# Running the second batch's attention and the first two feed chunks as joint units

## The chip, the cores and the metric

The kernel runs on one core of one Trainium2 chip. The metric is device time in microseconds (us), the median of the runs. Beside it there is a profile of one execution, from which all durations below are taken.

## The reference, cut to what matters

The program is a two-layer transformer on an input of 2 batches x 1024 tokens x 128 channels. Layer 0 (an RWKV block and a routed mixture of experts) is not touched. Layer 1 is an attention over 16 heads of width 8 and then a feed-forward sum over 8 dense experts:

```
qkh, vh = split(x @ qk_w.T + qk_b), split(x @ v_w.T + v_b)     # 16 heads of 8
probs = softmax(qkh qkh^T / sqrt(8) + hash mask)                # 1024 x 1024 per head
x = layernorm(x + probs vh)
out = sum over 8 experts of (silu(x @ Wg[e]) * (x @ Wu[e])) @ Wd[e]   # 128 -> 512 -> 128
x = layernorm(x + out)
```

The attention needs an exponential for each of 2 x 16 x 1024 x 1024 scores, and the feed needs a SiLU for each of 2048 x 8 x 512 hidden values. Both are functions of ScalarE (ACT).

## The kernel before

**Attention.** `attend` (L1675) goes through 8 groups G of four heads, four groups per batch. A group has 16 *units*: two halves of 512 query columns by eight tiles of 128 keys, so a batch has 64 units. One unit is: `scores` (L1855), four fp32r matmuls, one per head, each on 32 of the 128 rows of the PE array, into two slots of two PSUM banks each; two exponentials of 128x1024 on ACT (L1743), one for each slot; and `values` (L1881), eight fp32 matmuls on 32 columns each that add probabilities times values, with the denominator as an extra column, into a PSUM bank. There are three slots and four buffers of exponentials. TensorE (PE) runs the scores of unit u, then the values of unit u-2, then `aside(u)`: PE transposes for the output of the half just finished (`turn_out`, L1839) and for the q and k sides of the next group (L1483). VectorE (DVE) takes those results out of PSUM (L1766, L1755, L1758, L1475, L1479) and prepares the next group's sides (L1469, L1416 to L1428). Once per group, in `first_half`, it splits one expert's weights into a high and a low f16 part (`split`, L1770 and L1772), from a buffer that SP fills by three DMAs per expert (L1725, L1726).

**Feed.** `feed` (L1956) starts when all 128 units are done. The 2048 tokens are four *chunks* of 512; a chunk takes 32 *steps*, one for each expert and each 128 hidden units. A step is three f16 matmuls for the gate and three for the up part (L2217); a SiLU of 128x512 on ACT (L2119); the product on DVE (L2157); a copy to f16 on ACT (L2113, `high`); the remainder on DVE (L2150, `low`); and, two steps later (LAG = 2), three matmuls that add this step's share into the chunk's sum bank (L2203). Gate and up each have two PSUM banks that alternate. A chunk opens with one matmul (L2186) that puts the residual into its sum bank and closes with another (L2189). Normalizing the chunk's input (L2037 to L2057), its transposes (L2069) and the copies out of PSUM on ACT (L2032, L2033) are done during the chunk before; for chunks 0 and 1 the normalizing falls into the last attention group. Steps inside an expert pair run in a hardware loop (L2015).

Every engine executes its own instruction list in the order written here, and the lists meet only through semaphores. Between the two batches stands a conditional rescue path (L1511 on), which this data doesn't take.

Of the kernel before, what the change touches and what calls it, by code (L numbers as in the profile page):

```python
# [1430 lines left out]
def sides(nc, g, ctx):  # L1431
# [40 lines left out]

    def take_q(dve, G, half, ps):
        dve.wait_ge(q_turned, 2 * G + half + 1)
        nc.vector.tensor_copy(qT[:, G % 2, half * CH:(half + 1) * CH], ps).then_inc(qT_ready, 1)  # L1475
# [23 lines left out]
    stage.clear, stage.prepare, stage.take_q, stage.take_k = clear, prepare, take_q, take_k  # L1499
# [175 lines left out]
def attend(nc, g, a, m, ctx, pj, pr, rescued, following):  # L1675
# [18 lines left out]
    EXB = 4  # L1694

# [6 lines left out]
    slot = lambda n: pb[:, 2 * (n % SLOTS):2 * (n % SLOTS) + 2, :]  # L1702
    pv_bank = lambda half: pb[:, 6 + half, :]

# [5 lines left out]
    o_ready = sem("at_o_ready")  # L1710
# [23 lines left out]

    def scalar(act):
        for u in range(B * UPB):
            G, half, kt = of_unit(u)
            for pair in range(PAIRS):
                n = u * PAIRS + pair
                act.wait_ge(s_ready, 2 * (n + 1))  # L1740
                if pair == 0 and u >= EXB:
                    act.wait_ge(pv_done, u - EXB + 1)
                nc.scalar.activation(ex[:, u % EXB, 2 * pair:2 * pair + 2, :], slot(n), ACT.Exp).then_inc(exp_done, 1)  # L1743
# [4 lines left out]
            if G == NG - 1 and half == 0 and kt == 5:  # L1748
                following.take_x(act, 0, pv_bank(1))
# [12 lines left out]

    def vector(dve):
        def take_pv(G, half):
            dve.wait_ge(pv_done, G * UPG + (half + 1) * GT)
            nc.vector.tensor_copy(oT[:, half * CH:(half + 1) * CH], pv_bank(half)).then_inc(oT_ready, 1)  # L1766

# [13 lines left out]
        def first_half(G):  # L1781
            if G == 0:
                pj.stats(dve, 3)
                pj.norm(dve, 3)
                pj.take_qkv(dve, 2, 0, pv_bank(1))
                pj.take_qkv(dve, 2, 1, pv_bank(1))
            elif G != HG:
                take_pv(G - 1, 1)
                take_out(dve, G - 1, 1, pv_bank(1))
# [9 lines left out]
            if G < NG - 1:  # L1799
                pr.prepare(dve, G + 1)  # L1800
            else:
                following.norm_in_stats(dve, 0)
                following.norm_in(dve, 0)
            split(G)

        def second_half(G):
            take_pv(G, 0)
            take_out(dve, G, 0, pv_bank(0))
            if G < NG - 1:
                take_sides(G + 1)  # L1810
            else:
                following.norm_in_stats(dve, 1)
                following.low_x(dve, 0)
# [5 lines left out]
            if G == 2:  # L1819
                pj.bits_first(dve, 1)  # L1820
                pj.bits_last(dve, 1)

        for G in range(NG):
            first_half(G)
            second_half(G)
            if G == HG - 1:
                take_pv(G, 1)
                take_out(dve, G, 1, pv_bank(1))
                rescued.vector(dve)
        take_pv(NG - 1, 1)  # L1830

    def last_out(dve):
        take_out(dve, NG - 1, 1, pv_bank(1))

    def turn_out(pe, G, half):
        pe.wait_ge(oT_ready, HALVES * G + half + 1)
        for i in range(TPC):
            t = half * TPC + i
            last = nc.tensor.transpose(pv_bank(half)[:, i * P:(i + 1) * P], oT[:, t * P:(t + 1) * P], g.ident[:, :])  # L1839
        last.then_inc(o_turned, 1)  # L1840

    def tensor(pe):
        def scores(u):
            G, half, kt = of_unit(u)
            if kt == 0:
                pe.wait_ge(qT_ready, HALVES * G + half + 1)
            if half == 0 and kt % TPC == 0:
                pe.wait_ge(kT_ready, HALVES * G + kt // TPC + 1)
            if u >= 1:
                pe.wait_ge(exp_done, u * PAIRS - 1)  # L1850
            for pair in range(PAIRS):
                for i in range(2):
                    h = 2 * pair + i
                    part = slice(h * AUG, (h + 1) * AUG)
                    nc.tensor.matmul(slot(u * PAIRS + pair)[:, i, :], kT[part, G % 2, kt * P:(kt + 1) * P],  # L1855
                                     qT[part, G % 2, half * CH:(half + 1) * CH], start=True, stop=True).then_inc(s_ready, 1)

        def bank_free(G, half):
# [11 lines left out]
            if half == 1 and HG <= G < NG - 1:  # L1870
                pe.wait_ge(o_ready, HALVES * G)
            if half == 1 and G == NG - 1:
                pe.wait_ge(following.xh_ready, 1)

        def values(u):
# [4 lines left out]
            for h in range(HPG):  # L1880
                last = nc.tensor.matmul(pv_bank(half)[h * AUG:(h + 1) * AUG, :], va[:, G % 2, kt, h, :], ex[:, u % EXB, h, :],  # L1881
                                        start=(kt == 0), stop=(kt == GT - 1))
            last.then_inc(pv_done, 1)

        def aside(u):
            G, half, kt = of_unit(u)
            if half == 0 and kt == 3 and G not in (0, HG):
                turn_out(pe, G - 1, 1)
# [24 lines left out]
            if G == NG - 1 and half == 0 and kt == 5:  # L1913
                pe.wait_ge(o_ready, HALVES * G)
                following.turn_x(pe, 0, pv_bank(1))
            if half == 1 and kt == 3:
                turn_out(pe, G, 0)
            if half == 1 and G < NG - 1:
# [13 lines left out]
        for b in range(B):  # L1932
            for u in range(b * UPB, (b + 1) * UPB):
                scores(u)
                if u >= b * UPB + LAG:
                    values(u - LAG)
                aside(u)
            for u in range((b + 1) * UPB - LAG, (b + 1) * UPB):
                values(u)
            if b == 0:  # L1940
                turn_out(pe, HG - 1, 1)
                rescued.tensor(pe)

    def turn_last(pe):
        turn_out(pe, NG - 1, 1)
    stage.sync = sync
    stage.gpsimd = gpsimd
    stage.scalar = scalar
    stage.last_out = last_out
    stage.turn_last = turn_last  # L1950
    stage.vector = vector
    stage.tensor = tensor
    return stage


def feed(nc, g, a, m, ctx):  # L1956
# [10 lines left out]
    LAG = 2  # L1967
    STEPS = E * HC
    silu, h32, hh, hl, sums = m.silu, m.h32, m.hh, m.hl, m.sums
# [8 lines left out]
    pb = g.pb  # L1978
    gate_ps = lambda k: pb[:, 2 * (k % 2), :]
    up_ps = lambda k: pb[:, 2 * (k % 2) + 1, :]  # L1980
    sum_ps = lambda c: pb[:, 4 + c % 2, :]
# [7 lines left out]
    xT_ready = sem("fd_xT_ready")  # L1989
# [4 lines left out]
    silu_ready = sem("fd_silu_ready")  # L1994
    h_ready = sem("fd_h_ready")
# [5 lines left out]
    sums_turned = sem("fd_sums_turned")  # L2001
    out_vare_ready = sem("fd_out_vare_ready")
# [5 lines left out]
    def whole(eng, step, beside):  # L2008

        for c in range(NC):  # L2010
# [24 lines left out]
    def norm_stats(link, mv, of):  # L2035
        for i in range(TPC):
            last = nc.vector.bn_stats(stats[:, i, :], of[:, i * C:(i + 1) * C])  # L2037
        link(last)
        for i in range(TPC):
            last = nc.vector.bn_aggr(mv[:, i, :], stats[:, i, :])  # L2040
        link(last)

    def norm_in_stats(dve, c):
        link = chain(dve, dve_step, steps)
        b, t0, rows = c // CPB, (c % CPB) * TPC, slice(c * TPC, (c + 1) * TPC)
        zc = z[:, c % 2, :]
        link(nc.vector.tensor_tensor(  # L2047
            zc.rearrange("p (t g n) -> p t g n", t=TPC, g=HG),
            g.x0[:, rows, :].rearrange("p t (g n) -> p t g n", g=HG),
            g.ctx[:, b * HG:(b + 1) * HG, t0:t0 + TPC, :, :].rearrange("p g t h d -> p t g (h d)"), ALU.add))  # L2050
        norm_stats(link, mv_in, zc)
        nc.vector.tensor_scalar(vare[:, 0, :], mv_in[:, :, 1], LN_EPS, None, ALU.add).then_inc(in_vare_ready, 1)
# [8 lines left out]
    def low_x(dve, c):  # L2061
        dve.wait_ge(xh_ready, c + 1)
        nc.vector.tensor_tensor(g.xl[:, c * CH:(c + 1) * CH], xT[:, :], g.xh[:, c * CH:(c + 1) * CH],
                                ALU.subtract).then_inc(xl_ready, 1)
# [14 lines left out]
    def gpsimd(pool):  # L2079
# [15 lines left out]
        for c in range(NC):  # L2095
            if c >= 1:
                rsqrt_out(c - 1)
            if c < NC - 2:
                rsqrt_in(c + 2)
        rsqrt_out(NC - 1)  # L2100

    def scalar(act):
        def take_sums(c):
            act.wait_ge(summed, c + 1)
            if c >= 1:
                act.wait_ge(sums_turned, c)
            nc.scalar.activation(sums[:, :], sum_ps(c), ACT.Copy, scale=1.0 / W_SCALE).then_inc(sums_ready, 1)

        def high(n, k):

            act.wait_ge(h_ready, n + 1)
            wait(act, added, n - 2)
            nc.scalar.activation(hh[:, k, :], h32[:, k % 2, :], ACT.Copy).then_inc(hh_ready, 1)  # L2113

        def step(c, e, k):
            n = c * STEPS + e * HC + k
            act.wait_ge(gate_ready, n + 1)
            wait(act, h_ready, n - 1)
            nc.scalar.activation(silu[:, k % 2, :], gate_ps(k), ACT.Silu, scale=1.0 / W_SCALE).then_inc(silu_ready, 1)  # L2119
            if not (isinstance(n, int) and n == 0):  # L2120
                high(n - 1, (k - 1) % HC)
            if c >= 1 and isinstance(e, int) and e == 0 and k == LAG:
                take_sums(c - 1)

# [298 lines left out]
```

## Time and profile before

| | |
|---|---|
| median of 3 runs | 853.82 us (848.96 to 853.94) |
| the profiled execution | 851.56 us, its span 850.0 us, mean granted clock 0.968 |
| busy share of the span | PE 89%, ACT 72%, DVE 63%, POOL 8% |
| first batch's attention | 323.9 to 456.5 us |
| second batch's attention | 456.5 to 582.2 us |
| feed, 128 steps | 582.2 to 841.9 us |
| last normalization and store | 841.9 to 850.0 us |

Times of instructions are given in us from the start of the span. A matmul's busy time has its latency in it, so consecutive matmuls overlap; their true pace is the distance between their starts. The same holds for ACT: consecutive activations overlap a little. A line number is that of the kernel before.

### The profile page before, as it was taken

Reading aid. Unit: us, or ns where it says so; the run is one execution under the profiler, and the core shown is the slowest. Engines: PE = TensorE matmul, PEld = TensorE weight load, DVE = VectorE, ACT = ScalarE, POOL = GpSimd, SP = SyncE. Lnnn points to the kernel's source line nnn. Section 1 sums busy time; section 2 is a strip of 40 time slices with the busy share of each in tenths; the row PEclk is TensorE's granted clock in tenths of the full one; section 3 lists DMA queues with packets and bytes.
Section 4 is the critical chain, followed back from the end, with each engine's and each line's share of the span. In section 5 each row is a group of like instructions: output and inputs, shape, how many; then the busy total and the mean of one; then the engine's idle time right before and its main releaser. Section 6 shows DMA issues by size and latency. Waiting matters only on the chain.

```text
span 850.0 us, 15240 instructions
## 1 busy us (share of the span) xinstructions
PE 757.6 (89%) x5339; PEld 380.7 (45%) x5339; DVE 532.3 (63%) x1147; ACT 608.5 (72%) x957; POOL 64.6 (8%) x79
## 2 busy tenths in 40 slices
PE   5587868999999898989996989989999999999996
PEld 2365556777776663222222222223444444444442
DVE  4777876777978975443643134235767677776675
ACT  5644546788887866999996999997565555555553
POOL 2533220100101001000000000000000000000000
PEclk9879979999999999999997999999999999999999
DMA  7100000000000002100111010000000000000000
GB/s 238 51 1 1 0 8 1 2 2 2 2 2 2 2 2 76 38 17 22 38 39 39 1 39 1 1 1 1 1 0 2 0 13 1 0 13 1 0 13 13
DMA packets 18107, 14.49 MB, mean 17 GB/s; under 512 B 1093, under 2 KB 14840, under 8 KB 18040
## 3 DMA queue, kind: packets, MB, share of 16 engines
q1 hardware_dynamic: 18040, 13.60, 5.2%
q8 instruction: 42, 0.69, 0.3%
q14 instruction: 25, 0.20, 0.1%
HBM read 12.55 MB, written 1.05 MB: 16 GB/s over the span
## 4 chain that ended last, share of the span: by engine, by line
PE 33%; ACT 14%; issue 10%; DVE 3%; POOL 0%; DVEq 0%; POOLq 0%; ACTq 0%
ACT ex_scores L1743 14%; PE pb L2217 13%; PE pb L2203 7%; PE pb L1881 6%; PE pb L1855 3%; PE pb L1483 2%; DVE fd_hl L2150 1%; PE pb L1839 1%; PE pb L1374 1%; DVE fd_stats L2037 0%; ACT ex_scores L2119 0%; DVE moe L2142 0%; DVE moe L2047 0%; DVE w1l L1772 0%; PE pb L2069 0%
## 5 line engine op out<-in xcount | busy, mean ns | idle before, releaser
L1743 ACT ACTIVATE ex_scores<-pb 128x1024 f32<-128x1024 f32 x256 | 239.1, 1062 | 19.7 <-PE pb L1855 17.6
L2119 ACT ACTIVATE ex_scores<-pb 128x512 f32<-128x512 f32 x128 | 76.4, 597 | 107.2 <-PE pb L2217 107.2
L1881 PE MATMUL pb<-ex_scores,va 128*32 128x512 f32 x1024 | 138.5, 615 | 0.4 <-ACT ex_scores L1743 0.4
L2157 DVE SCALAR_TENSOR_TENSOR ex_scores<-pb,ex_scores 128x512 f32<-128x512 f32 x128 | 88.5, 692 | 74.3 <-PE pb L2217 61.3
L949 ACT ACTIVATE h<-pb,cols 128x512 f32<-128x512 f32 x128 | 89.6, 700 | 34.3 <-issue 17.4
L967 DVE TENSOR_TENSOR hl<-h,hh 128x512 f16<-128x512 f32 x128 | 87.4, 706 | 31.4 <-ACT hh L950 30.4
L2217 PE MATMUL pb<-xh,w1h 128*128 128x512 f16 x256 | 97.0, 379 | 0.0
L2217 PE MATMUL pb<-xl,w1h 128*128 128x512 f16 x256 | 97.0, 379 | 0.0
L2217 PE MATMUL pb<-xh,w1l 128*128 128x512 f16 x256 | 97.0, 379 | 0.0
L1855 PE MATMUL pb<-qT,kT 32*128 32x512 f32 x512 | 66.4, 507 | 29.0 <-ACT ex_scores L1743 21.6
L924 PE MATMUL pb<-w0h,hh 128*128 128x128 f16 x512 | 88.6, 221 | 2.2 <-DVE hl L967 2.2
L950 ACT ACTIVATE hh<-pb,cols 128x512 f16<-128x512 f32 x128 | 90.1, 704 | 0.0
L924 PE MATMUL pb<-w0h,hl 128*128 128x128 f16 x512 | 88.7, 221 | 0.0
L924 PE MATMUL pb<-w0l,hh 128*128 128x128 f16 x512 | 88.6, 221 | 0.0
L2150 DVE TENSOR_TENSOR fd_hl<-ex_scores,fd_hh 128x512 f16<-128x512 f32 x128 | 87.3, 682 | 0.1
L2113 ACT ACTIVATE fd_hh<-ex_scores 128x512 f16<-128x512 f32 x128 | 79.6, 622 | 0.9 <-DVE ex_scores L2157 0.9
L1855 PEld LDWEIGHTS pb<-qT,kT 32*128 32x128 f32 x512 | 25.4, 186 | 107.1 <-ACT ex_scores L1743 82.4
L924 PEld LDWEIGHTS pb<-w0h,hh 128*128 128x128 f16 x512 | 50.5, 99 | 5.5 <-DVE hl L967 2.7
L924 PEld LDWEIGHTS pb<-w0l,hh 128*128 128x128 f16 x512 | 50.5, 99 | 3.0
L2203 PE MATMUL pb<-fd_hh,w1h 128*128 128x512 f16 x128 | 48.7, 380 | 3.5 <-DVE fd_hl L2150 3.1
L924 PEld LDWEIGHTS pb<-w0h,hl 128*128 128x128 f16 x512 | 50.5, 99 | 0.0
L911 PE MATMUL pb<-xh,w0h 128*128 128x512 f16 x128 | 49.1, 383 | 0.3 <-issue 0.3
(266 smaller groups left out, 1078.2 us busy)
## 6 DMA issues: line engine op xcount, KB each, us to landing
raw<-in_L_ffn_w_dram SPq DMA_DIRECT2D x16, 256.0 KB, 5.9
at_raw<-in_L_ffn_Wg_dram SPq DMA_DIRECT2D x8, 256.0 KB, 2.6
at_raw<-in_L_ffn_Wu_dram SPq DMA_DIRECT2D x8, 256.0 KB, 3.0
at_raw<-in_L_ffn_Wd_dram SPq DMA_DIRECT2D x8, 256.0 KB, 3.5
x<-in_L_attn_x_dram SPq DMA_DIRECT2D x4, 256.0 KB, 2.9
out_dram<-moe SPq DMA_DIRECT2D x4, 256.0 KB, 2.3
w_v<-in_L_attn_W_value_dram SPq DMA_DIRECT2D x1, 256.0 KB, 4.4
w_k<-in_L_attn_W_key_dram SPq DMA_DIRECT2D x1, 256.0 KB, 3.9
```

The lines of the kernel that those rows point to most:

```text
L924: last = nc.tensor.matmul(out_bank(q)[:, tok], lhs[:, q % 2, k, tok], rhs[:, e, w2], start=(k == 0 and j == 0), stop=(k == HC - 1 and j == 2))
L949: nc.scalar.activation(h32[:, k, :], hid_bank(k), ACT.Relu, scale=1.0 / W_SCALE, bias=b1)
L950: nc.scalar.activation(hh[:, q % 2, k, :], hid_bank(k), ACT.Relu, scale=1.0 / W_SCALE, bias=b1).then_inc(hh_ready, 1)
L967: nc.vector.tensor_tensor(hl[:, q % 2, k, :], h32[:, k, :], hh[:, q % 2, k, :], ALU.subtract).then_inc(hl_ready, 1)
L1743: nc.scalar.activation(ex[:, u % EXB, 2 * pair:2 * pair + 2, :], slot(n), ACT.Exp).then_inc(exp_done, 1)
L1855: nc.tensor.matmul(slot(u * PAIRS + pair)[:, i, :], kT[part, G % 2, kt * P:(kt + 1) * P], qT[part, G % 2, half * CH:(half + 1) * CH], star ...
L1881: last = nc.tensor.matmul(pv_bank(half)[h * AUG:(h + 1) * AUG, :], va[:, G % 2, kt, h, :], ex[:, u % EXB, h, :], start=(kt == 0), stop=(kt ...
L2113: nc.scalar.activation(hh[:, k, :], h32[:, k % 2, :], ACT.Copy).then_inc(hh_ready, 1)
L2150: nc.vector.tensor_tensor(hl[:, k, :], h32[:, k % 2, :], hh[:, k, :], ALU.subtract).then_inc(hl_ready, 1)
L2157: nc.vector.scalar_tensor_tensor(out=h32[:, k % 2, :], in0=up_ps(k), scalar=1.0 / W_SCALE, in1=silu[:, k % 2, :], op0=ALU.mult, op1=ALU.mu ...
L2203: last = nc.tensor.matmul(sum_ps(c), w[:, bass.ds(e, 1), wd], h[:, k, :], start=False, stop=False, skip_group_check=True)
L2217: last = nc.tensor.matmul(ps, lhs[:, bass.ds(e, 1), w], rhs[:, x], start=(i == 0), stop=(i == 2))
```

## The change

The second batch's 64 units are no longer run alone. In unit w of that batch (w = 0 to 63), from w = 3 on, PE also runs feed step n = w - 3, so that 61 of the 64 steps of chunks 0 and 1 lie inside the attention. Steps 61 to 63 and chunks 2 and 3 follow afterwards, as before.

The PSUM banks are shared out anew for this stretch: two slots of scores instead of three, bank 6 for the values, and banks 4, 5 and 7 for gate, up and sums. The transposes of the asides go into the gate bank once its SiLU has read it. Score pairs are issued one at a time. Only the order on ACT and PE of a joint unit is quoted whole, that of DVE only in part (it does `product`, the asides' copies, `low`, parts of `prepare`, and the normalizing of chunks 0 to 2 at fixed units).

```diff
+    JOINT_SLOTS = 2
+    JOINT_EXB = 3
+    BEGIN = 3
+    JOINT_STEPS = UPB - BEGIN
...
+    gate_ps, up_ps = following.joint_gate, following.joint_up
+    joint_pv = pb[:, 6, :]
+    side_ps = gate_ps
...
+    def exponential(act, u, pair):
+        n = u * PAIRS + pair
+        act.wait_ge(s_ready, 2 * (n + 1))
...
+        nc.scalar.activation(ex_of(u)[:, 2 * pair:2 * pair + 2, :], slot(n), ACT.Exp).then_inc(exp_done, 1)
...
+    def joint_scalar(act):
+        for w in range(UPB):
+            n = w - BEGIN - 1
+            exponential(act, UPB + w, 0)
+            if n >= 0:
+                following.silu_of(act, n, n % HC, gate_ps)
+            if n == following.STEPS + following.LAG - 1:
+                following.take_sums(act, 0)
+            exponential(act, UPB + w, 1)
+            if n >= 1:
+                following.high(act, n - 1, (n - 1) % HC)
+        following.silu_of(act, JOINT_STEPS - 1, (JOINT_STEPS - 1) % HC, gate_ps)
+        following.high(act, JOINT_STEPS - 2, (JOINT_STEPS - 2) % HC)
...
+    def silu_of(act, n, k, ps):
+        act.wait_ge(gate_ready, n + 1)
+        wait(act, h_ready, n - 1)
+        nc.scalar.activation(silu[:, k % 2, :], ps, ACT.Silu, scale=1.0 / W_SCALE).then_inc(silu_ready, 1)
...
+    def joint_tensor(pe):
+        def next_scores(u, pair):
+            if u == UPB:
+                pe.wait_ge(exp_done, UPB * PAIRS)
+            else:
+                pe.wait_ge(exp_done, u * PAIRS + pair - 1)
+            scores(pe, u, pair)
...
+        next_scores(UPB, 0)
+        next_scores(UPB, 1)
+        for w in range(UPB):
+            n = w - BEGIN
+            G, at = HG + w // UPG, w % UPG
+            if w < UPB - 1:
+                next_scores(UPB + w + 1, 0)
+            if w >= 1:
+                joint_values(UPB + w - 1)
+            if at == 1 and w > 1:
+                side_free(n - 1)
+                turn_out(pe, G - 1, 1, side_ps)
...
+            if w == 2:
+                pe.wait_ge(o_ready, HALVES * HG)
+                following.turn_x(pe, 0, side_ps)
...
+            if w < UPB - 1:
+                next_scores(UPB + w + 1, 1)
+            if n >= following.LAG:
+                following.joint_add(pe, n - following.LAG)
+            if n < 0:
+                continue
...
+            if n >= 1:
+                pe.wait_ge(following.silu_ready, n)
+            following.gate(pe, n, gate_ps)
+            if n >= 1:
+                pe.wait_ge(following.h_ready, n)
+            following.up(pe, n, up_ps)
```

DVE splits two experts per group of the first batch instead of one per group of both, and the feed's lag between a step and its addition grows from two steps to three:

```diff
-            split(G)
+            pr.prepare(dve, G + 1)
+            split(2 * G)
...
         def second_half(G):
...
+            take_sides(G + 1)
...
+            split(2 * G + 1)
...
-    LAG = 2
-    STEPS = E * HC
+    stage.LAG = LAG = 3
+    stage.STEPS = STEPS = E * HC
+    FIRST_WHOLE = CPB
```

Chunk 0's normalizing moves from the last attention group to the first joint units; for chunks 0, 1 and 2 the copies of the turned input out of PSUM (`copy_x`, `high_x`) go from ACT to DVE, and chunk 0's sums are turned and normalized inside the joint stretch. In the part that is left of the feed, `turn_last` (the last half's transposes) stands behind step 61:

```diff
+        for n in range(before.JOINT_STEPS, FIRST_WHOLE * STEPS):
+            step(n // STEPS, n % STEPS // HC, n % HC)
+            if n == before.JOINT_STEPS:
+                before.turn_last(pe)
```

## Rows read from the trace of the kernel before

**Rows 1.** Busy time of each engine by stretch: second batch's attention.
```profile
core 0: us, PE busy (x) PEld busy (x) DVE busy (x) ACT busy (x) POOL busy (x), PEclk, DMA share, GB/s
456.50:582.20 125.70, 110.07 (x848) 31.85 (x848) 40.70 (x102) 121.21 (x131) 2.40 (x2) 0.95 0.04 14
```

**Rows 2.** Page, costliest groups: busy, mean ns | idle before, releaser.
```profile
L1743 ACT ACTIVATE ex_scores<-pb 128x1024 f32<-128x1024 f32 x256 | 239.1, 1062 | 19.7 <-PE pb L1855 17.6
L2119 ACT ACTIVATE ex_scores<-pb 128x512 f32<-128x512 f32 x128 | 76.4, 597 | 107.2 <-PE pb L2217 107.2
```

**Rows 3.** Timeline of PE, 446 to 450: start, duration, line, shape, count.
```profile
446.12 1.07 PE L1881 MATMUL pb<-ex_scores,va 128*32 128x512 f32 x8
447.12 0.66 PE L1483 MATMUL pb<-ident,ks 128*128 128x128 f32 x4
447.70 0.51 PE L1855 MATMUL pb<-qT,kT 32*128 32x512 f32 x4
448.14 1.07 PE L1881 MATMUL pb<-ex_scores,va 128*32 128x512 f32 x8
```

**Rows 4.** Timeline of PE in the feed: ten matmuls on; steps 61 and 65; chunk 2's opening.
```profile
648.68 0.38 PE L2217 MATMUL pb<-xl,w1h 128*128 128x512 f16 x1
...
650.84 0.38 PE L2217 MATMUL pb<-xh,w1h 128*128 128x512 f16 x1
...
704.20 0.38 PE L2217 MATMUL pb<-xh,w1h 128*128 128x512 f16 x1
...
713.03 0.38 PE L2217 MATMUL pb<-xh,w1h 128*128 128x512 f16 x1
...
715.19 0.38 PE L2186 MATMUL pb<-xh,fd_eye 128*128 128x512 f16 x1
```

**Rows 5.** Groups by line, ACT: every table load of the span.
```profile
L271 ACT ACT_TABLE_LOAD x1 | 1.3, 1283 | 0.8 <-PEq L2410 0.8
L2119 ACT ACT_TABLE_LOAD x1 | 1.3, 1283 | 0.0
```

**Rows 6.** Timeline of ACT where the attention ends and the feed begins.
```profile
575.59 5.61 ACT L1743 ACTIVATE ex_scores<-pb 128x1024 f32<-128x1024 f32 x6
581.22 1.28 ACT L2119 ACT_TABLE_LOAD   x1
583.33 0.60 ACT L2119 ACTIVATE ex_scores<-pb 128x512 f32<-128x512 f32 x1 [0.82 <-PE pb L2217]
```

**Rows 7.** Timeline of ACT in the feed: a SiLU and the copy behind it.
```profile
622.50 0.61 ACT L2119 ACTIVATE ex_scores<-pb 128x512 f32<-128x512 f32 x1
622.97 0.64 ACT L2113 ACTIVATE fd_hh<-ex_scores 128x512 f16<-128x512 f32 x1
```

**Rows 8.** Timeline of DVE, first batch: `take_pv` and `take_out`, groups 2 and 3.
```profile
424.20 0.69 DVE L1766 COPY x<-pb 128x512 f32<-128x512 f32 x1
427.07 0.26 DVE L1755 RECIPROCAL at_rden<-pb 128x16 f32<-128x16 f32 x1 [2.18 <-PE pb L1839]
...
451.71 0.69 DVE L1766 COPY x<-pb 128x512 f32<-128x512 f32 x1 [1.19 <-PE pb L1881]
```

**Rows 9.** Timeline of DVE: the two instructions of a `split`.
```profile
433.05 0.95 DVE L1770 TENSOR_SCALAR w1h<-at_raw 128x1536 f16<-128x1536 f32 x1
434.04 1.76 DVE L1772 SCALAR_TENSOR_TENSOR w1l<-at_raw,w1h 128x1536 f16<-128x1536 f32 x1
```

**Rows 10.** Timeline of ACT and PE at the second batch's start.
```profile
457.37 5.81 ACT L1743 ACTIVATE ex_scores<-pb 128x1024 f32<-128x1024 f32 x6 [7.17 <-PE pb L1855]
...
461.12 1.94 PE L1881 MATMUL pb<-ex_scores,va 128*32 128x512 f32 x8
```

**Rows 11.** Timeline of DVE: normalizing chunk 0, first and last instruction group.
```profile
556.01 0.68 DVE L2047 TENSOR_TENSOR moe<-x,ctx 128x512 f32<-128x512 f32 x1
...
559.37 1.11 DVE L2057 TENSOR_SCALAR x<-moe,fd_mv_in,fd_rs 128x128 f32<-128x128 f32 x4 [1.15 <-POOL fd_rs L2087]
```

**Rows 12.** Busy time by stretch, layer 0, where PE often pauses; columns as in rows 1.
```profile
100.00:150.00 50.00, 39.61 (x281) 28.64 (x281) 36.74 (x87) 25.12 (x46) 4.99 (x8) 0.86 0.01 4
```

More of the change, by code:

```diff
@@ L1733, in gpsimd @@
         pj.hash_root(pool, 1)
+    def exponential(act, u, pair):
+        n = u * PAIRS + pair
+        act.wait_ge(s_ready, 2 * (n + 1))
+        if pair == 0 and u == UPB:
+            act.wait_ge(pv_done, UPB)
+        elif pair == 0 and u < UPB and u >= EXB:
+            act.wait_ge(pv_done, u - EXB + 1)
+        elif pair == 0 and u >= UPB + JOINT_EXB:
+            act.wait_ge(pv_done, u - JOINT_EXB + 1)
+        nc.scalar.activation(ex_of(u)[:, 2 * pair:2 * pair + 2, :], slot(n), ACT.Exp).then_inc(exp_done, 1)
     def scalar(act):
-        for u in range(B * UPB):
-            G, half, kt = of_unit(u)
+        for u in range(UPB):
             for pair in range(PAIRS):
[L1739 to L1743, printed above, removed]
+                exponential(act, u, pair)
             if u == 1:
@@ L1821, in second_half @@
                 pj.bits_last(dve, 1)
-        for G in range(NG):
+            split(2 * G + 1)
+        for G in range(HG):
             first_half(G)
             second_half(G)
[L1826 to L1835, printed above, removed]
+        take_pv(dve, HG - 1, 1, pv_bank(1))
@@ L1869, in bank_free, with early_values @@
                 pe.wait_ge(pj.n1_ready, 2)
[L1870 to L1875, printed above, removed]
+        def early_values(u):
             G, half, kt = of_unit(u)
@@ L1879, in values @@
                 bank_free(G, half)
[L1880 to L1883, printed above, removed]
+            values(pe, u, pv_bank(half))
         def aside(u):
             G, half, kt = of_unit(u)
-            if half == 0 and kt == 3 and G not in (0, HG):
-                turn_out(pe, G - 1, 1)
+            if half == 0 and kt == 3 and G != 0:
+                turn_out(pe, G - 1, 1, pv_bank(1))
             if G == 0 and half == 0:
@@ L1930, in aside @@
                     pr.turn_k(pe, G + 1, 1, pv_bank(0))
[L1932 to L1942, printed above, removed]
+        for u in range(UPB):
+            both_scores(u)
+            if u >= LAG:
+                early_values(u - LAG)
+            aside(u)
@@ L2094, in gpsimd @@
         rsqrt_in(1)
[L2095 to L2113, printed above, removed]
+        rsqrt_out(0)
@@ L2115, in step, with high, scalar @@
+    def high(act, n, k):
+        act.wait_ge(h_ready, n + 1)
+        wait(act, added, n - LAG)
+        nc.scalar.activation(hh[:, k, :], h32[:, k % 2, :], ACT.Copy).then_inc(hh_ready, 1)
+    def scalar(act, before):
         def step(c, e, k):
             n = c * STEPS + e * HC + k
[L2117 to L2121, printed above, removed]
@@ L2159, in step @@
-            if not (isinstance(n, int) and n == 0):
-                low(n - 1, (k - 1) % HC)
-        def beside(c, part):
-            if part == 0 and c == 0:
-                before.last_out(dve)
-            if part == 0 and c >= 1:
-                norm_out_stats(c - 1)
+            product(dve, n, k, up_ps(k))
+            low(dve, n - 1, (k - 1) % HC)
+        def beside(c, part):
+            if part == 0 and c == FIRST_WHOLE:
+                norm_in_stats(dve, c + 1)
+            if part == 1:
+                stats_out(dve, c - 1)
+                spread_out(dve, c - 1)
@@ L2167, in beside @@
             if part == 1 and c < NC - 1:
                 norm_in(dve, c + 1)
-            if part == 2 and c >= 1:
-                norm_out(c - 1)
-            if part == 2 and c < NC - 1:
+            if part == 2:
+                norm_out(dve, c - 1)
+            if part == 3 and c < NC - 1:
                 low_x(dve, c + 1)
-            if part == 3 and c < NC - 2:
-                norm_in_stats(dve, c + 2)
+        for n in range(before.JOINT_STEPS, FIRST_WHOLE * STEPS):
+            step(n // STEPS, n % STEPS // HC, n % HC)
+            if n == before.JOINT_STEPS:
+                before.last_out(dve)
@@ new lines, in vector, with half_products @@
+        low(dve, NC * STEPS - 1, HC - 1)
+        stats_out(dve, NC - 1)
+        spread_out(dve, NC - 1)
+        norm_out(dve, NC - 1)
+    def half_products(pe, c, e, k, ps, lo, done):
+        x = slice(c * CH, (c + 1) * CH)
+        w = slice(lo + k * P, lo + (k + 1) * P)
+        for i, (lhs, rhs) in enumerate(((g.w1h, g.xh), (g.w1h, g.xl), (g.w1l, g.xh))):
+            last = nc.tensor.matmul(ps, lhs[:, bass.ds(e, 1), w], rhs[:, x], start=(i == 0), stop=(i == 2))
+        last.then_inc(done, 1)
@@ new lines, in begin, with end, add @@
+    def begin(pe, c, before):
+        if c == 1:
+            pe.wait_ge(sums_ready, 1)
+        if c == FIRST_WHOLE:
+            pe.wait_ge(before.o_ready, NG * (T // CH))
+        nc.tensor.matmul(sum_ps(c), eye[:, :], g.xh[:, c * CH:(c + 1) * CH], start=True, stop=False, skip_group_check=True)
+    def end(pe, c):
+        nc.tensor.matmul(sum_ps(c), eye[:, :], g.xl[:, c * CH:(c + 1) * CH], start=False, stop=True,
+                         skip_group_check=True).then_inc(summed, 1)
+    def add(pe, c, e, k, n):
+        pe.wait_ge(hl_ready, n + 1)
+        wd = slice(2 * H + k * P, 2 * H + (k + 1) * P)
+        for w, h in ((g.w1h, hh), (g.w1h, hl), (g.w1l, hh)):
+            last = nc.tensor.matmul(sum_ps(c), w[:, bass.ds(e, 1), wd], h[:, k, :], start=False, stop=False,
+                                    skip_group_check=True)
+        last.then_inc(added, 1)
@@ L2213, in step @@
-            wait(pe, h_ready, n - 1)
-            for ps, lo, done in ((gate_ps(k), 0, gate_ready), (up_ps(k), H, up_ready)):
-                w = slice(lo + k * P, lo + (k + 1) * P)
-                for i, (lhs, rhs) in enumerate(((g.w1h, g.xh), (g.w1h, g.xl), (g.w1l, g.xh))):
-                    last = nc.tensor.matmul(ps, lhs[:, bass.ds(e, 1), w], rhs[:, x], start=(i == 0), stop=(i == 2))
-                last.then_inc(done, 1)
+            pe.wait_ge(silu_ready, n - 1)
+            pe.wait_ge(h_ready, n - 1)
@@ L2230, in tensor @@
-        pe.wait_ge(eye_ready, 2)
-        pe.wait_ge(xl_ready, 1)
-        begin(0)
+                add(pe, c - 1, E - 1, k - LAG + HC, n - LAG)
+                if k == LAG - 1:
+                    end(pe, c - 1)
+                    begin(pe, c, before)
+            else:
+                add(pe, c, e - 1, k - LAG + HC, n - LAG)
         def beside(c, part):
-            if part == 0 and c == 0:
-                before.turn_last(pe)
-            if part == 0 and c >= 1:
-                turn_sums(c - 1)
+            if part == 1:
+                turn_sums(pe, c - 1, sum_ps(c - 1))
@@ L2239, in beside @@
             if part == 2 and c < NC - 1:
                 turn_x(pe, c + 1, turn_ps)
+        for n in range(before.JOINT_STEPS, FIRST_WHOLE * STEPS):
+            step(n // STEPS, n % STEPS // HC, n % HC)
+            if n == before.JOINT_STEPS:
+                before.turn_last(pe)
         whole(pe, step, beside)
         for k in range(HC - LAG, HC):
-            add(NC - 1, E - 1, k, NC * STEPS - HC + k)
-        end(NC - 1)
-        turn_sums(NC - 1)
+            add(pe, NC - 1, E - 1, k, NC * STEPS - HC + k)
```

429 lines of the change are left out of this document (304 added, 125 removed).

## The prediction

> **What bounds the kernel now.** I read the busy time by stretch first, then the page's groups with their idle times, then the timelines of single engines. In the second batch's attention ACT is busy 121.21 of 125.70 us [rows 1]; its exponentials there are what everything waits for. In the feed it is the other way round: ACT stood idle 107.2 us before its SiLUs, all of it put down to PE's gate matmuls [rows 2]. So one stretch is bound by ACT with PE at ease, the next by PE with ACT at ease, and the change lays half of the second beside the first. What that is worth is read from what one unit and one step cost each engine.
>
> PE: eight value matmuls take 1.00 us to the next start (446.12 to 447.12), four transposes 0.58, four score matmuls 0.44 [rows 3]. Ten f16 matmuls lie between 648.68 and 650.84, 0.216 us each [rows 4], so a step's nine take 1.94 us. The four score matmuls together take what two f16 ones would: they run side by side on their 32 rows. ACT: six exponentials end 5.61 us after the first starts [rows 6]; with 1.06 for the last [rows 2] that is (5.61 - 1.06) / 5 = 0.91 from one to the next. SiLU to copy is 0.47 [rows 7].
>
> **The row that decides.** The whole span has two loads of ACT's function table, 1283 ns each: one at the start and one on the line of the SiLU [rows 5]. The second stands between the last exponential and the first SiLU [rows 6]; none stands between exponentials and copies. So whatever table holds the exponential does not hold the SiLU. Before, the two functions met once. In a joint unit ACT's order is exponential, SiLU, exponential, copy: one load ahead of the SiLU and one ahead of the second exponential, if the SiLU's table doesn't hold the exponential either (rival 1). SiLUs 0 to 59 cost 60 x 2 loads and SiLU 60 one more: 121 where there was one.
>
> The Trainium skill, "ScalarE: Activation LUTs", section "Table sets: the hidden batching unit", has the rule that this change goes against: batch activations by set, not by function. By that rule, the two loads per unit belong into the sum, and the trace agrees as far as it goes, with one load at its one meeting of the two.
>
> **A joint unit, on ACT.** The load began 0.02 us after the last exponential's end (575.59 + 5.61 = 581.20, against 581.22) [rows 6], so a load doesn't overlap what is before it. From one second exponential to the next: 0.91 to the copy, 0.47 to the next unit's first exponential, 1.06 until that ends, 0.02, load 1.28, SiLU 0.60, 0.02, load 1.28: 5.64 us. What lies between a load's end and the next activation no row isolates: the one load is followed by 0.82 us of idle, put down to the gate matmul [rows 6]. The bounds are 0 and 0.82. I take 0.03 after each, near zero because that idle has a named cause; that makes **5.70 us per unit**, and the ends make 5.64 and 7.28.
>
> **The same unit, on PE.** Score pairs are now issued apart. One pair costs between 0.22 and 0.44, as the four ran side by side; I take 0.44, since taking two of four away shortens nothing that runs in parallel. Then 0.44 + 1.00 + 0.44 + 1.94 = 3.82, and 23 asides of 0.58 spread over 64 units add 0.21 on average: 4.0 against ACT's 5.70. DVE has two operations of 0.7 and asides, under 4. So ACT bounds the unit if no wait joins the engines into a longer ring. The ring to check: second score pair waits for the second exponential's end (1.06 after its start); then 0.44, addition 0.65, gate 0.65 and some 0.25 of latency: gate done at 3.05, while ACT's first load ends at 0.91 + 0.47 + 1.06 + 0.02 + 1.28 = 3.74. The SiLU finds its gate ready with 0.7 us to spare. The asides lie ahead of the second score pair, in PE's idle time, and their copies on DVE end before the gate needs the bank. The one shared gate bank, two slots and three exponential buffers therefore cost nothing under the loads; without them (rival 1) PE would be the cover's limit.
>
> **The start.** Four more `split`s of 0.95 + 1.76 = 2.71 us [rows 9] fall into DVE's second halves of the first batch, ahead of `take_pv`. Their DMAs are issued a half group earlier each, and nothing else is queued on SP; at no cost. POOL, 2.40 of 125.70 us busy [rows 1], takes the same inverse roots in another order; at no cost either, as long as it stays idle. In group 2 `take_pv` ends at 424.89 and the transposes for which DVE waits are done at about 427.0 after starting some 0.7 earlier [rows 8]: 1.4 of the 2.71 is covered, 1.3 shows. At the batch's end 1.19 is covered [rows 8], 1.5 shows. Groups 0 and 1: covered by waits, bound 0 to 2. Sum 2.8. The first joint exponential is then at 457.37 + 2.8 = 460.2 [rows 10]. Unit 2's first exponential ends four paces and one duration later, at 464.9; scores and values bring PE to 466.3, where it turns chunk 0, whose normalizing (4.48 us from 556.01 to 560.48 [rows 11], begun at 459.8) is done at 464.2. Transposes to 466.9, three copies on DVE at 0.69 plus latency to 469.1, gate 0.65 + 0.2 to 470.0, SiLU 0.6, load 1.28: the second exponential of unit 4 starts at about 472. In this stretch the change still hides nothing and adds no load.
>
> **The sum.** From unit 4 to unit 63 are 59 x 5.70 = 336 us: 808.3. That exponential ends at 809.4, the last values take 1.0, and step 61 starts at 810.4. Before, step 61 started at 704.20: step 65 is the last one ahead of chunk 2's opening [rows 4], and the four steps back from it lead there. From there to the span's end were 145.8 us. Added: PE waits in `turn_last` behind step 61 for DVE, which first does product 60, `low`, `high_x` and `take_pv`, about 2. Taken off: the longer lag spares some of the feed's small waits for the low part, about 2, bounds 0 and 5. Span 956.2; with the 1.56 us that lie around the span in the profiled execution, 957.8, against its 851.56. The median, 853.82, lies 2.3 higher; I forecast **959 us**, 12% slower.
>
> **Rivals.** (1) *One table serves both.* The SiLU's table might hold the exponential too; no row shows an exponential after a SiLU. Then only one load is left and PE bounds: 470 + 59 x 3.82 + 19 x 0.58 + 1.5 = 708 for step 61, 3.7 later than before: about **857**, no change to be measured; with score pairs at 0.22, 13 less: 844. It decides at the second exponential of unit 4. For it: nothing but the gap in the rows. Chance 0.05. This also says that the plan gains little: an attention unit and a step cost 125.7 / 64 = 1.96 [rows 1] and about 2.0 now, and 3.82 and asides together.
> (2) *A switch is dearer than its load.* If the engine really idles 0.82 after each load, the unit is 7.28: 59 x 1.58 = 93 more, **1052**. Against: that idle ends with the gate matmul. Chance 0.06. The same page, section "What ACT_TABLE_LOAD costs", adds a drain of about 1.38 us to each switch, 2.66 in all; by that figure the time would be some 1115 (an estimate). The trace disagrees ahead of the load, where 0.02 us pass, and can't tell behind it.
> (3) *TensorE falls to its lower clock.* PE would be busy some 4.0 of 5.70, 70%; where it was busy 39.61 of 50 the granted clock was 0.86, so part of that stretch ran at 1.2 GHz [rows 12]. At the second batch's start, after a pause, eight value matmuls took 1.94 rather than 1.07 [rows 10]. If half of the units ran so, the ring through the gate would be 1.06 + 2 x 1.74 + 0.25 = 4.8 instead of 3.05, and the SiLU 1.05 late: 30 x 1.05 = 32, **991**; all of it at half clock, PE itself 7.6 per unit: 1071. For the full clock: the pauses are under 2 us each. Chance 0.07, most of it near the first figure.
>
> **The numbers.** The forecast, 0.82; rivals 0.05, 0.06, 0.07. The forecast's own range: no gap after loads (-4), no start delays (-3), more from the lag (-3), against some gap (0.2 each is 24) or a few slow-clock stretches: 947 to 985. Taking in the nearer half of rival 3, 945 to 1000 holds 8 in 10. A measurement here can tell about 1% from no change. Faster by over 1%: 0.02 (rival 1 with cheap score pairs); within 1%: 0.03; slower: 0.95.
>
> **What would show it.** Right: some 122 table loads on ACT between 468 and 811, exponentials in the joint stretch a mean of 2.85 us apart, PE waiting for ACT ahead of the second score pair, PE's busy share in the stretch well under that of the feed. Wrong: one or two loads in all (rival 1); idle on ACT behind each load with no releaser (rival 2); a granted clock under 0.95 through the stretch, with SiLUs waiting for gate matmuls (rival 3).

## The result: 962.7 us, 12.9% slower

The changed kernel takes 962.71 us in the median (961.59 to 965.67), against 853.88: a ratio of 1.1288 (95% interval 1.1248 to 1.1327). Its profiled execution took 965.67 us, its span 964.2. The forecast was 959 us, from one mechanism: the exponential and the SiLU are in different function tables of ACT, and the joint units alternate them.

In the page's groups of the changed kernel the 61 + 60 table loads stand behind the 128 SiLUs and the exponentials, where [rows 5] had one.

```profile
L1776 ACT ACTIVATE ex_scores<-pb 128x1024 f32<-128x1024 f32 x256 | 250.0, 1038 | 25.0 <-PE pb L1956 23.2
...
L2361 ACT ACTIVATE ex_scores<-pb 128x512 f32<-128x512 f32 x128 | 76.4, 597 | 60.5 <-PE pb L2429 59.8
...
L2361 ACT ACT_TABLE_LOAD x61 | 78.3, 1283 | 1.1
L1776 ACT ACT_TABLE_LOAD x60 | 77.0, 1283 | 1.0
```

Busy time by stretch of the changed kernel (start of the joint stretch, the stretch from the first SiLU load on, the rest), columns as in [rows 1]:

```profile
core 0: us, PE busy (x) PEld busy (x) DVE busy (x) ACT busy (x) POOL busy (x), PEclk, DMA share, GB/s
456.50:473.00 16.50, 11.46 (x54) 3.58 (x54) 5.58 (x19) 8.77 (x9) 1.03 (x1) 0.59 0.01 3
473.00:818.00 345.00, 272.07 (x1350) 93.41 (x1352) 116.89 (x234) 336.73 (x361) 3.02 (x3) 0.94 0.01 1
818.00:960.00 142.00, 137.05 (x645) 62.27 (x637) 100.69 (x194) 79.86 (x143) 4.05 (x4) 0.99 0.02 4
```

ACT is busy 98% of the joint stretch, and 121 loads of 1.283 us, 155 us, are nearly half of that. The unit below (timeline of ACT) is what [rows 6] and [rows 7] were put together to: 5.68 us from one load to the next of its kind, where the prediction had 5.70.

```profile
640.48 1.28 ACT L1776 ACT_TABLE_LOAD   x1
641.77 1.02 ACT L1776 ACTIVATE ex_scores<-pb 128x1024 f32<-128x1024 f32 x1
642.70 0.62 ACT L2367 ACTIVATE fd_hh<-ex_scores 128x512 f16<-128x512 f32 x1
643.21 1.02 ACT L1776 ACTIVATE ex_scores<-pb 128x1024 f32<-128x1024 f32 x1
644.25 1.28 ACT L2361 ACT_TABLE_LOAD   x1
645.54 0.60 ACT L2361 ACTIVATE ex_scores<-pb 128x512 f32<-128x512 f32 x1
646.16 1.28 ACT L1776 ACT_TABLE_LOAD   x1
```

A load waits for what is before it (643.21 + 1.02, then 644.25), and the next activation starts 0.01 us behind it (640.48 + 1.28, then 641.77). On PE, in the same kernel's timeline of all engines, the second score pair (648.53) waits for ACT, and PE idles 1.71 us ahead of it:

```profile
645.33 0.50 PE L1956 MATMUL pb<-qT,kT 32*128 32x512 f32 x2
...
645.76 1.06 PE L1962 MATMUL pb<-ex_scores,va 128*32 128x512 f32 x8
...
648.53 0.50 PE L1956 MATMUL pb<-qT,kT 32*128 32x512 f32 x2 [1.71 <-ACT ex_scores L1776]
...
648.96 0.39 PE L2449 MATMUL pb<-fd_hh,w1h 128*128 128x512 f16 x1
```

### The profile page after: what moved, and what is told of

The parts are those of the page before. It is cut to its first block, busy times and chain, and to the rows that moved or that the text cites. A ratio compares the mean times of both kernels' runs of the same rounds, so it can differ in the third digit from the quotient of the medians.

```text
span 964.2 us, 14812 instructions
## 1 busy us (share of the span) xinstructions
PE 811.2 (84%) x5339; PEld 392.0 (41%) x5339; DVE 540.5 (56%) x1154; ACT 764.4 (79%) x1071; POOL 64.3 (7%) x79
## 4 chain that ended last, share of the span: by engine, by line
ACT 29%; PE 21%; issue 13%; DVE 3%; POOLq 0%; POOL 0%; ACTq 0%; DVEq 0%
ACT ex_scores L1776 16%; PE pb L2429 8%; ACT L1776 7%; PE pb L2449 5%; ACT L2361 3%; PE pb L1962 3%; PE pb L1956 3%; ACT fd_hh L2367 3%; PE pb L1505 1%; DVE w1l L1822 1%; PE pb L1374 1%; PE pb L1944 0%; ACT ex_scores L2361 0%; DVE w1h L1820 0%; DVE x L1815 0%
## 5 line engine op out<-in xcount | busy, mean ns | idle before, releaser
L1776 ACT ACTIVATE ex_scores<-pb 128x1024 f32<-128x1024 f32 x256 | 250.0, 1038 | 25.0 <-PE pb L1956 23.2
L1956 PE MATMUL pb<-qT,kT 32*128 32x512 f32 x512 | 98.8, 515 | 90.0 <-ACT ex_scores L1776 83.2
L1956 PEld LDWEIGHTS pb<-qT,kT 32*128 32x128 f32 x512 | 36.8, 188 | 197.0 <-ACT ex_scores L1776 157.5
L2429 PE MATMUL pb<-xh,w1h 128*128 128x512 f16 x256 | 103.3, 403 | 0.3 <-issue 0.2
L2429 PE MATMUL pb<-xl,w1h 128*128 128x512 f16 x256 | 102.7, 401 | 0.0
L2429 PE MATMUL pb<-xh,w1l 128*128 128x512 f16 x256 | 101.9, 398 | 0.0
L2449 PE MATMUL pb<-fd_hh,w1l 128*128 128x512 f16 x128 | 51.1, 399 | 0.0
```

The costliest lines, as they stand in the source:

```text
L1776: nc.scalar.activation(ex_of(u)[:, 2 * pair:2 * pair + 2, :], slot(n), ACT.Exp).then_inc(exp_done, 1)
L2429: last = nc.tensor.matmul(ps, lhs[:, bass.ds(e, 1), w], rhs[:, x], start=(i == 0), stop=(i == 2))
L2449: last = nc.tensor.matmul(sum_ps(c), w[:, bass.ds(e, 1), wd], h[:, k, :], start=False, stop=False, skip_group_check=True)
```

## The experiments

All ratios are to the kernel before, run on the same chip.

**1. The loads taken away, all else kept.** SiLU becomes Tanh, which needs no other table than the exponential's.

```diff
-        nc.scalar.activation(silu[:, k % 2, :], ps, ACT.Silu, scale=1.0 / W_SCALE).then_inc(silu_ready, 1)
+        nc.scalar.activation(silu[:, k % 2, :], ps, ACT.Tanh, scale=1.0 / W_SCALE).then_inc(silu_ready, 1)
```

> The changed kernel with ACT's SiLU replaced by Tanh, a function that layer 0 uses beside the exponential without a table load; the output is therefore not the SiLU's. Everything else (order, banks, waits, lengths) stays. Theory (the 121 table loads are the whole price): one load in all, the joint unit is bound by TensorE at 3.82 plus 0.2 of asides plus 0.1 of changes between matmul shapes, 4.1 us; 60 x (5.76 - 4.1) = 99 us less than 963: 860 us (850 to 870). Rival (the shared gate bank, two score slots and the order by pairs tie the engines into a ring that is slow without any load): stays over 900 us, with SiLU waiting for gate or PE for score slots.

Measured: 865.49 us, ratio 1.0167 (1.0137 to 1.0198), and one load in the whole span. 97 us of the 109 are gone with the loads and nothing else: a Tanh takes the SiLU's 0.597 us. PE's timeline in this kernel, a unit without an aside:

```profile
602.50 0.50 PE L1956 MATMUL pb<-qT,kT 32*128 32x512 f32 x2
602.93 1.07 PE L1962 MATMUL pb<-ex_scores,va 128*32 128x512 f32 x8
603.93 0.50 PE L1956 MATMUL pb<-qT,kT 32*128 32x512 f32 x2
604.36 0.39 PE L2449 MATMUL pb<-fd_hh,w1h 128*128 128x512 f16 x1
...
606.40 0.50 PE L1956 MATMUL pb<-qT,kT 32*128 32x512 f32 x2
```

The unit takes 3.90 us (602.50 to 606.40), without a pause on PE; one with an aside takes 4.49, and the mean from unit 4 on is 4.09. So PE bounds it, as rival 1's sum had it (3.82 and 0.21, so 4.03). A pair of scores takes 0.43, no less than all four did [rows 3]. What is left, 12 us over the kernel before, says that the change, as it stands, isn't worth its costs even without the loads.

**2. Half of the loads.**

```diff
-        nc.scalar.activation(silu[:, k % 2, :], ps, ACT.Silu, scale=1.0 / W_SCALE).then_inc(silu_ready, 1)
+        nc.scalar.activation(silu[:, k % 2, :], ps, ACT.Tanh if joint and n % 2 == 0 else ACT.Silu, scale=1.0 / W_SCALE).then_inc(silu_ready, 1)
```

> The changed kernel with Tanh in the even steps of the joint stretch and SiLU in the odd ones (so the output is not the reference's): half of the loads. Theory: a unit with SiLU takes about 5.7 us and one with Tanh 4.1 where the two don't overlap across units, 4.9 in the mean: 963 - 60 x 0.8 = 911 us; where ACT can run ahead by its two slots some of a load hides behind PE, down to (5.7 + 2.8) / 2 = 4.25 per unit, 873 us. I expect 905. Rival (one load or the mere presence of the second function is what costs, not their number): within 10 us of 860 or of 963.

Measured: 895.01 us, ratio 1.0502 (1.0467 to 1.0537), with 31 + 30 loads. Neither end of the rival, and under the 905 expected: from one first exponential to the next, units with SiLU mostly took 5.69 us and those with Tanh 3.49, less than the 3.90 of experiment 1. A long and a short one together take 9.2, less than 5.68 + 3.90, so part of the loads hides where they are not in every unit. Half of them cost 30 of the 97 us: the price grows with their number, but not in proportion.

**3. The same switches in the other kernel.** The kernel before, with its copy to f16 made an Exp.

```diff
-            nc.scalar.activation(hh[:, k, :], h32[:, k % 2, :], ACT.Copy).then_inc(hh_ready, 1)
+            nc.scalar.activation(hh[:, k, :], h32[:, k % 2, :], ACT.Exp, scale=0.001).then_inc(hh_ready, 1)
```

> The kernel before with the feed's copy to f16 computed as Exp (of a thousandth of the product, so its output isn't the reference's) instead of Copy: two table loads in each of the 128 steps, none added elsewhere. Theory (a switch costs its load of 1.28 us and nothing behind it): a step becomes 0.60 + 0.02 + 1.28 + 0.01 + 0.62 + 0.02 + 1.28 + 0.01 = 3.84 instead of 2.03, 128 x 1.81 = 232 us more: 1085 us. Rival (a switch costs 2.66 us, load and drain, wherever the engine has not drained already): 6.6 us per step, 1440 us.

Measured: 1091.15 us in two runs, ratio 1.2796 (1.2729 to 1.2862), 127 loads on each of the two lines. The timeline of ACT in its feed:

```profile
699.10 1.28 ACT L2119 ACT_TABLE_LOAD   x1
700.39 0.60 ACT L2119 ACTIVATE ex_scores<-pb 128x512 f32<-128x512 f32 x1
701.01 1.28 ACT L2113 ACT_TABLE_LOAD   x1
702.30 0.63 ACT L2113 ACTIVATE fd_hh<-ex_scores 128x512 f16<-128x512 f32 x1
702.95 1.28 ACT L2119 ACT_TABLE_LOAD   x1
```

3.85 us a step, as the loads and activations add up (3.84). So the loads cost the same without joint units, and nothing comes behind one. The drain that the Trainium skill, "ScalarE: Activation LUTs", section "What ACT_TABLE_LOAD costs", adds to each switch is not in this trace: by its 2.66 us the step would have been some 6.5 (an estimate).

**4. An exact joint stretch without switches.** SiLU from Tanh, with one more product on DVE: gate/2 x (tanh(gate/2) + 1).

```diff
+        nc.scalar.activation(silu[:, k % 2, :], ps, ACT.Tanh, scale=0.5 / W_SCALE).then_inc(silu_ready, 1)
...
+        nc.vector.scalar_tensor_tensor(out=silu[:, k % 2, :], in0=silu[:, k % 2, :], scalar=1.0, in1=gate,
+                                       op0=ALU.add, op1=ALU.mult).then_inc(gate_used, 1)
```

> The changed kernel, exact: in the joint stretch SiLU is made from Tanh of half the gate on ACT and one more product on DVE ((t + 1) x gate, then x up with half the factor); from step 61 on the real SiLU. Two loads in all. Theory: DVE gets 0.69 us more per unit, 2.8 of 4.1, which hides; as with Tanh alone, 860 us (850 to 872), so no faster than the kernel before. Rival (DVE's longer chain gate, product, up joins the ring): 870 to 890.

Measured: 866.16 us, ratio 1.0166 (1.0130 to 1.0201), units of 3.90 and 4.49 as in experiment 1. DVE's product hides.

**5. Four scores together again.**

```diff
-                pe.wait_ge(exp_done, u * PAIRS + pair - 1)
+                pe.wait_ge(exp_done, u * PAIRS)
...
                 next_scores(UPB + w + 1, 0)
+                next_scores(UPB + w + 1, 1)
             if w >= 1:
                 joint_values(UPB + w - 1)
...
-            if w < UPB - 1:
-                next_scores(UPB + w + 1, 1)
```

> As the exact Tanh version, but the four score matmuls of a unit are issued together again, ahead of the values, and ACT's order is exponential, exponential, copy, Tanh. Theory: a pair alone takes PE as long as all four (0.43 us in the changed kernel's trace), so 0.43 x 61 = 26 us go: 834 us (825 to 845), 2% faster than the kernel before. Rival (ACT must now finish both exponentials before the next scores start, and that ring, 0.5 + 0.91 + 1.06 plus copy and Tanh in between, is longer than PE's 3.7): 850 to 870.

Measured: 847.93 us, ratio 0.9949 (0.9922 to 0.9975). The plain unit fell to 3.48 us, by the 0.43 expected; the total missed the 834. PE's timeline shows a part of it:

```profile
570.85 1.06 PE L1962 MATMUL pb<-ex_scores,va 128*32 128x512 f32 x8
571.85 0.66 PE L1505 MATMUL pb<-ident,ks 128*128 128x128 f32 x4
572.34 0.38 PE L2464 MATMUL pb<-fd_hh,w1h 128*128 128x512 f16 x1
...
572.77 0.38 PE L2464 MATMUL pb<-fd_hh,w1l 128*128 128x512 f16 x1
573.29 0.39 PE L2444 MATMUL pb<-xh,w1h 128*128 128x512 f16 x1
...
574.69 0.51 PE L1956 MATMUL pb<-qT,kT 32*128 32x512 f32 x4
```

The unit with an aside takes 4.28 (570.41 to 574.69), 0.8 more than a plain one instead of 0.59: from the addition's last matmul (572.77) to the gate's first (573.29) pass 0.52 rather than 0.22, while DVE copies the aside out of the gate bank (its timeline):

```profile
572.54 0.69 DVE L1501 CAST kT<-pb 128x512 fp32r<-128x512 f32 x1 [0.63 <-PE pb L1505]
```

In 21 units with an aside that is 3 to 4 us. Another 6 is the base, which experiments 1 and 4 had put at 865 and 866 instead of 860. What is left, some 4 us, no row isolates: the runs of this kernel lie between 843.74 and 851.03 us, and the profiled one took 843.97.

**6. Order on PE and place of the splits.** Addition, aside, values in every joint unit; the second split of each group ahead of `take_out`.

```diff
-            if w >= 1:
-                joint_values(UPB + w - 1)
+            if n >= following.LAG:
+                following.joint_add(pe, n - following.LAG)
...
-            if n >= following.LAG:
-                following.joint_add(pe, n - following.LAG)
+            if w >= 1:
+                joint_values(UPB + w - 1)
...
             take_pv(dve, G, 0, pv_bank(0))
+            split(2 * G + 1)
             take_out(dve, G, 0, pv_bank(0))
...
-            split(2 * G + 1)
```

> As e4 (exact, four scores together), with two moves. In the first batch the second split of a group stands behind take_pv of the first half, where DVE idled 3.5 us, instead of at the end. In the joint unit PE's order is scores, addition, aside, values, gate, up, so that DVE's copy of the aside runs beside the values instead of ahead of the gate. Theory: 4 us from the splits and 0.25 x 19 = 5 us from the asides: 839 (834 to 845), 1.6% faster than the kernel before. Rival (the aside then waits for the gate bank, or the addition for the low part): same as e4, 848.

Measured: 845.85 us, ratio 0.9922 (0.9894 to 0.9949), where 839 was expected; the intervals of this ratio and of experiment 5's overlap. Units with an aside fell to 4.03, but plain ones rose to 3.59:

```profile
545.63 0.51 PE L1956 MATMUL pb<-qT,kT 32*128 32x512 f32 x4
546.08 0.39 PE L2464 MATMUL pb<-fd_hh,w1h 128*128 128x512 f16 x1
...
546.52 0.38 PE L2464 MATMUL pb<-fd_hh,w1l 128*128 128x512 f16 x1
546.83 1.06 PE L1962 MATMUL pb<-ex_scores,va 128*32 128x512 f32 x8
...
549.22 0.51 PE L1956 MATMUL pb<-qT,kT 32*128 32x512 f32 x4
```

Ahead of the values lie 0.31 us (546.52 to 546.83) where f16 matmuls follow at 0.216. The Trainium skill, "TensorEngine Tiling (Array Packing)", section "Key Properties", says that a change of tiling mode drains the engine; this agrees with the extra 0.1, and the order here has one change more. And the splits gained little (from the first batch's first `take_out` to its last 106.08 us, against 106.58 in experiment 5): in the changed kernel DVE had 3.5 us of idle time at that place in groups 0 and 3, but only 0.75 and 0.95 in groups 1 and 2.

**7. The best version.** The new order only in units with an aside, the splits placed by group.

```diff
+            aside = (at == 1 and w > 1) or at == GT + 1 or (G < NG - 1 and 11 <= at <= 14) or w in (2, 15, 39, 63)
+            if w >= 1 and not aside:
+                joint_values(UPB + w - 1)
+            if n >= following.LAG:
+                following.joint_add(pe, n - following.LAG)
...
+            if w >= 1 and aside:
+                joint_values(UPB + w - 1)
```

> Exact, as e7, but the changed order on TensorE (addition, aside, values) only in units with an aside; the others keep scores, values, addition, because each change of matmul shape cost 0.1 us in e7's trace (plain units 3.59 instead of 3.48). Extra splits placed by group: at the end in groups 0 and 1, in two parts in group 2, behind take_pv in group 3. Theory: 0.11 x 40 = 4 us from the plain units and up to 2 us at the second batch's start: 840 against e7's 846 (836 to 845), 1.5% faster than the kernel before. Rival (the slower plain unit has another cause than its place in the order): 846.

Measured: 839.15 us, ratio 0.9849 (0.9818 to 0.9880), units of 3.48 and 4.02. From unit 4 to unit 63 it took 216.5 us, against 220.6 in experiment 5, and from the first `take_out` to the last 104.23. It beats both kernels, the one before by 1.5%.

**8. The splits alone, in the kernel before.**

```diff
-            split(G)
+            if G < HG:
+                split(2 * G)
...
+            if G < HG:
+                split(2 * G + 1)
```

> The kernel before with only the weight splits moved: two experts per group in the first batch, none in the second. By the prediction's step 2.8 us more; by the changed kernel's trace, where the second batch's first scores came 4.1 us later, 4 us: 857 against 853. Rival (the late start of the second batch in the changed kernel has another cause, such as the different end of layer 0): within 1 us of the kernel before. In the trace, take_out of the first batch's end should come 4 us later than in the kernel before, counted from the first scores.

Measured: 855.78 us, ratio 1.0039 (1.0015 to 1.0063). In its trace the first batch's last `take_out` came 106.86 us after its first; in the kernel before it was 104.00, in the changed kernel 106.83. So the splits cost 2.8 us there, the prediction's figure, not 4, and at its places: 1.2 us in group 2 (1.3 in its sum) and 1.6 at the batch's end (1.5). The other 1.2 of the later start lie ahead of the first extra split, where traces of the same code differ by more: the first `take_out` came at 352.14 us in experiment 1 and at 346.94 in experiment 10.

**9. The lag alone, in the kernel before.**

```diff
-    LAG = 2
+    LAG = 3
...
-            wait(act, added, n - 2)
+            wait(act, added, n - LAG)
...
-            wait(dve, added, n - 2)
+            wait(dve, added, n - LAG)
```

> The kernel before with the feed's lag between step and addition raised from 2 to 3. By the prediction's step (2 us in 67 steps) about 4 us less over 128 steps: 849 (845 to 853). Rival (the waits for the low part are taken over by the next wait, for SiLU or product): no change.

Measured: 850.91 us, ratio 0.9966 (0.9940 to 0.9993), 3 us less for 128 steps (0.6 to 5.1 by the interval); about half, 1.5, falls to the 67 steps left in the changed kernel, where 2 were taken.

**10. PE's pauses filled.** Ten joint units of the changed kernel had taken 5.85 to 6.49 us. The last of them, in the timeline of ACT, has its SiLU wait for the gate:

```profile
806.22 1.28 ACT L2361 ACT_TABLE_LOAD   x1
808.33 0.60 ACT L2361 ACTIVATE ex_scores<-pb 128x512 f32<-128x512 f32 x1 [0.82 <-PE pb L2429]
808.95 1.28 ACT L1776 ACT_TABLE_LOAD   x1
```

In PE's timeline of this unit the f16 matmuls start 0.42 us apart instead of 0.216:

```profile
806.38 0.63 PE L2449 MATMUL pb<-fd_hh,w1l 128*128 128x512 f16 x1
806.80 0.63 PE L2429 MATMUL pb<-xh,w1h 128*128 128x512 f16 x1
```

Its granted clock was 0.74, so part of it ran at 1.2 GHz; the unit ahead of it had 1.00 (columns as in [rows 1]):

```profile
798.08:803.75 5.67, 3.97 (x21) 1.33 (x21) 1.85 (x7) 5.61 (x6) 1.01 (x1) 1.00 0.00 0
803.75:810.24 6.49, 5.41 (x21) 1.75 (x21) 2.41 (x6) 5.62 (x7) 0.00 (x0) 0.74 0.01 3
```

The experiment puts seven f16 matmuls, whose result nothing reads, into PE's pause in each unit without an aside:

```diff
+            if n >= 1 and not aside:
+                side_free(n - 1)
+                for i in range(7):
+                    nc.tensor.matmul(side_ps, following.eye[:, :], g.xh[:, 0:CH], start=True, stop=True)
```

> The changed kernel with seven extra f16 matmuls of 128x512 into the free gate bank, where TensorE waits 1.9 us for the second exponential, in joint units without an aside; nothing reads them. Theory (the ten joint units that took 5.85 to 6.49 instead of 5.68 us did so because TensorE ran at its lower clock after its pauses): the granted clock stays at 1.0 through the stretch, nearly all units take 5.68, 5 us less: 957 against 962.7. Rival (those units are long for another reason, or the extra matmuls delay the score pair): same or more, 962 to 970.

Measured: 957.06 us, ratio 1.1241 (1.1218 to 1.1263), against the 1.1288 (1.1248 to 1.1327) of the changed kernel: the intervals overlap a little, so the size of the gain is read from the traces. From unit 4 to unit 63 it took 335.0 us instead of 339.7, with the stretch's granted clock full:

```profile
473.00:810.00 337.00, 309.34 (x1600) 110.14 (x1598) 116.23 (x230) 333.52 (x357) 3.02 (x3) 1.00 0.01 2
```

Nine of the ten long units now take 5.68. The tenth, from unit 37 to unit 38, takes 6.17 in both kernels, at full clock: in it ACT also copies chunk 0's sums out of PSUM (timeline of ACT in this experiment):

```profile
663.52 0.59 ACT L2361 ACTIVATE fd_sums<-pb 128x512 f32<-128x512 f32 x1
```

So rival 3 was there, in nine of 59 units: with pauses of up to 1.7 us in each unit PE fell to 1.2 GHz now and then, its gate matmuls came too late for the SiLU, and that cost 4.7 us. More work on PE made the kernel faster.

## Why the prediction was right

- **The mechanism.** 121 loads were counted from ACT's order in a joint unit; 121 stand in the trace. That the SiLU's table doesn't hold the exponential, which no row of before could show, is shown by the 60 loads on the exponential's line, and that they are the cause by experiments 1 and 3, which take them out of one kernel and put them into the other. Rival 1 is refuted as an account of this kernel, but its sum, 857, came near what experiment 1 measured without loads, 865.
- **The unit.** 5.70 forecast, 5.68 measured for the undisturbed one. The gap behind a load, taken as 0.03 between bounds of 0 and 0.82, is 0.01; the 0.82 of [rows 6] was the gate's, as its releaser said, and 0.82 shows again where the gate came late (experiment 10). Rival 2 falls.
- **The clock.** The mean from unit 4 to unit 63 was 5.757: 339.7 us instead of 336.3. Experiment 10 shows that the lower clock cost 4.7 of this; the sum had left it out and held it as rival 3, with half of the units late by about 1 us, where nine were late by 0.2 to 0.8. The sign set for that rival, a granted clock under 0.95, was met by a hair (0.94). ACT's copy of chunk 0's sums, which the sum had at nothing, cost 0.5. Against these stand a unit slightly shorter than forecast (1.3 in 59) and unit 4, which has no copy to f16 yet (0.5).
- **The start.** The second exponential of unit 4 began at 476.2 instead of 472. The second batch's scores started 4.1 us later than before instead of 2.8; the splits are 2.8 of that, and the other 1.2 lie ahead of them (experiment 8). From the batch's first exponential to the second of unit 4 then took 14.8 us instead of 11.8. The sum had priced PE's work there at full pace, though [rows 10] had 1.94 us for eight value matmuls; they took 1.94 again, at a granted clock of 0.59 up to 473.0. That the clock is all of these 3 us is read from the timeline; no run takes it away.
- **The rest.** From that exponential of unit 63 (815.9) to the end took 148.3 us; the sum had 956.2 - 808.3 = 147.9. Its two small terms, 2 added and 2 taken off, were each somewhat too large and nearly cancel: PE idled 1.08 us ahead of `turn_last`'s transposes, and the lag gave some 1.5 (experiment 9).

The differences add up: 4.2 at the start, 3.4 in the units and 0.4 in the rest are 8.0, from the span of 956.2 to 964.2.

The prediction also said that the plan had little to gain, since an attention unit and a step together cost 3.96 us before and 4.0 joined. Experiment 1 measured 4.09. The gain is in the 0.43 that the pairs apart waste: with all four scores together the joint unit without an aside is 3.48, and only then does joining the two stretches pay, by 0.5 to 1.5% (experiments 5 to 7).

## What to carry to other kernels

Before two stretches are interleaved, list for each engine what the order alternates, and look in the trace for what separated the two kinds before: a single table load at the border of two phases becomes two per iteration. A function can sometimes be had from one in the table that is already loaded, as SiLU here from Tanh, for one operation on an engine that has time to spare. And add up the engine that is to be filled: what ran side by side in one go, as the four score matmuls on 32 rows each did here, cost its full time again when it was issued in parts.

## What the runs showed of the hardware

- An ACT table load took 1.283 us, in each of the 121 here and the 254 of experiment 3; it began 0.02 us after the activation ahead of it had ended, and the next one, if its input was ready, began 0.01 us behind it.
- A pair of 32-row fp32r score matmuls of 512 columns holds PE for 0.43 us, as four do.
- Going from full-size matmuls to ones on part of the array cost about 0.1 us: 0.31 between starts where 0.216 is usual.
- With a pause of up to 1.7 us of PE in every unit the granted clock of the joint stretch was 0.94, at 1.2 GHz in parts of it; with the pauses mostly filled it was 1.00.
